# Moving GpSimd's residual copies and the norms' small operations ahead of the step size's corrections

### What does this kernel compute?

```python
h = concat([patches(x) + pos, emb[rosa(x_txt)]])        # 196 + 128 tokens
x = layernorm(h)                                        # norm 0
xp, z = split(x @ W_in); xp = silu(xp)
dt = softplus((xp @ W_x)[..., :48] @ W_dt + b_dt)       # the step size
# per token: state = exp(dt*A)*state + (dt*xp)*B ; ys = sum over states(state*C)
m = x + ((ys + D_skip*xp) * silu(z)) @ W_out
h = h + layernorm(m) * gamma + beta                     # norm 1
h = h + ffn(layernorm(h))                               # norm 2; ffn is tanh GELU
```

### Which lines change?

`h_post` gets two buffers, by the parity of the batch element. GpSimd's list of operations within a step is put in another order: the residual copies go from unit 5 to unit 3, the text copy and the first correction (`th - corr`) from unit 6 to unit 5, norm 2 from unit 7 to unit 6 and ahead of the second correction (`relu + corr`), norm 0 from unit 8 to unit 7 and ahead of the sum that makes `dt`. The other engines' code is the same.

```diff
@@ -160,7 +160,7 @@
         img = sb("img", [P, 2, IMGW])
         h = sb("h", [P, 2, 3, C])
         xn = sb("xn", [P, 2, 3, C])
-        h_post = sb("h_post", [P, 3, C])
+        h_post = sb("h_post", [P, 2, 3, C])
         x_post = sb("x_post", [P, 3, C])
         res = sb("res", [P, 3, C])
         xn2 = sb("xn2", [P, 3, C])
@@ -325,9 +325,9 @@
         place = big[:, NE:2 * NE].bitcast(I32)
         txt = obuf[:, 0, 0, 0:NTXT].bitcast(I32)
         best = xn2[:, :, 0:NTXT]
-        best_i = h_post[:, 0, 0:NTXT].bitcast(I32)
-        row_base = h_post[:, 1, 0:NTXT].bitcast(I32)
-        rows_f = h_post[:, 2, 0:NTXT]
+        best_i = h_post[:, 0, 0, 0:NTXT].bitcast(I32)
+        row_base = h_post[:, 0, 1, 0:NTXT].bitcast(I32)
+        rows_f = h_post[:, 0, 2, 0:NTXT]
         none_f = x_post[:, 0, 0:NTXT]
         wx_raw = th[:, 0, 0:KD * (R + 2 * NS)].rearrange("p (k n) -> p k n", k=KD)
         pos_id = small[:, 0:2].bitcast(I32)
@@ -566,38 +566,39 @@
                                                 bounds_check=V - 1, oob_is_err=False).then_inc(emb_in, 16)
                     if j == 3 and s.behind:
                         norm(c, 1)
+                    if j == 3 and s.scan:
+
+                        wait_alone(pool, xn_done, b.count(3, 3))
+                        if s.out:
+                            wait_alone(pool, h2_done, c.count(1, 0))
+                        nc.gpsimd.tensor_tensor(h_post[:, b.par], h[:, b.par], beta[:, None, :].broadcast_to([P, 3, C]),
+                                                ALU.add).then_inc(h_posted, 1)
+                        nc.gpsimd.tensor_copy(x_post[:], xn[:, b.par]).then_inc(x_posted, 1)
                     if j == 4 and s.behind:
                         wait_alone(pool, mixed_done, c.count(3, 3))
                         nc.gpsimd.tensor_tensor(xn2[:], xn2[:], gamma[:, None, :].broadcast_to([P, 3, C]), ALU.mult)\
                             .then_inc(scaled, 1)
                         wait_alone(pool, scaled, c.count(1, 1))
-                        nc.gpsimd.tensor_tensor(res[:], xn2[:], h_post[:], ALU.add).then_inc(h2_done, 1)
-                    if j == 5 and s.scan:
-
-                        wait_alone(pool, xn_done, b.count(3, 3))
-                        if s.behind:
-                            wait_alone(pool, h2_done, c.count(1, 1))
-                        nc.gpsimd.tensor_tensor(h_post[:], h[:, b.par], beta[:, None, :].broadcast_to([P, 3, C]), ALU.add)\
-                            .then_inc(h_posted, 1)
-                        nc.gpsimd.tensor_copy(x_post[:], xn[:, b.par]).then_inc(x_posted, 1)
-                    if j == 6 and s.front:
+                        nc.gpsimd.tensor_tensor(res[:], xn2[:], h_post[:, c.par], ALU.add).then_inc(h2_done, 1)
+                    if j == 5 and s.front:
                         wait_alone(pool, emb_in, f.count(16, 16))
                         wait_alone(pool, h_posted, b.count(1, 1))
                         nc.gpsimd.tensor_copy(h[:, f.par, 2, :], txt_emb[:]).then_inc(txt_copied, 1)
-                    if j == 6 and s.ahead:
+                    if j == 5 and s.ahead:
 
                         wait_alone(pool, sp_act, a.count(4, 3))
                         nc.gpsimd.tensor_tensor(corr[:], th[:, 0:KD], corr[:], ALU.subtract).then_inc(sp_fix, 1)
+                    if j == 6 and s.behind:
+                        norm(c, 2)
+                    if j == 6 and s.ahead:
                         wait_alone(pool, sp_fix, a.count(2, 1))
                         nc.gpsimd.tensor_tensor(corr[:], relu[:], corr[:], ALU.add).then_inc(sp_fix, 1)
-                    if j == 7 and s.behind:
-                        norm(c, 2)
+                    if j == 7 and s.front:
+                        norm(f, 0)
                     if j == 7 and s.ahead:
                         wait_alone(pool, sp_act, a.count(4, 4))
                         wait_alone(pool, sp_fix, a.count(2, 2))
                         nc.gpsimd.tensor_tensor(dt[:], dt[:], corr[:], ALU.add).then_inc(dt_done, 1)
-                    if j == 8 and s.front:
-                        norm(f, 0)
                     if j == 8 and s.ahead:
                         for k in range(KD):
                             wait_alone(pool, u_saved[k], a.count(16, 0))
```

### Where does the old version spend its time?

The page is one execution under the profiler, slowest core; times in us unless marked ns, Lnnn a source line. Parts: engine busy times, 40 slices in busy tenths (PEclk is TensorE's granted clock), DMA queues, the critical chain, the costliest instruction groups (busy, mean ns, idle before and its releaser), DMA issues.

```text
span 4649.4 us, 63715 instructions
## 1 busy us (share of the span) xinstructions
PE 3573.8 (77%) x16165; PEld 2087.0 (45%) x16165; DVE 3848.3 (83%) x3768; ACT 3361.2 (72%) x6023; POOL 3753.8 (81%) x2786
## 2 busy tenths in 40 slices
PE   3677877877877877877877877877877877877876
PEld 2344544444444444444444444444444444444444
DVE  6788888888888888888888888888888888888885
ACT  1677777777777777777777777777777777777774
POOL 2788888888888888888888888888888888888884
PEclk9688888888888888888888888888888888888877
DMA  2332332332332332332332332332332322322320
GB/s 58 120 111 93 107 110 93 107 110 88 112 110 87 112 110 83 116 110 83 116 106 85 118 106 86 118 105 86 119 101 90 119 96 95 119 98 93 113 86 20
DMA packets 187983, 464.56 MB, mean 100 GB/s; under 512 B 23701, under 2 KB 97236, under 8 KB 187952
## 3 DMA queue, kind: packets, MB, share of 16 engines
q1 hardware_dynamic: 182352, 463.54, 29.8%
q0 software_dynamic: 5600, 0.67, 0.1%
HBM read 388.14 MB, written 82.18 MB: 101 GB/s over the span
## 4 chain that ended last, share of the span: by engine, by line
PE 31%; issue 21%; DVE 17%; POOL 16%; ACT 12%; DMA 1%; DVEq 1%; POOLq 1%; ACTq 0%; SPq 0%
PE work L801 12%; DVE states L994 10%; PE y_ps L788 6%; POOL big L539 6%; PE y_ps L823 4%; ACT states L635 4%; ACT xn L642 4%; DVE big L1004 3%; POOL corr L590 3%; PE work L815 2%; POOL h_post L580 2%; POOL xn L571 2%; PE y_ps L787 2%; ACT L739 2%; PE work L808 2%
## 5 line engine op out<-in xcount | busy, mean ns | idle before, releaser
L994 DVE TENSOR_TENSOR_SCAN states<-states,big 128x972 f32<-128x972 f32 x1024 | 2236.6, 2184 | 597.5 <-ACT states L635 556.9
L539 POOL TENSOR_TENSOR big<-big,bcr 128x972 f32<-128x972 f32 x1024 | 2302.3, 2257 | 441.8 <-DVE states L994 294.7
L635 ACT ACTIVATE states<-big,A 128x324 f32<-128x324 f32 x3072 | 1463.5, 523 | 284.7 <-DVE big L1004 282.8
L1004 DVE TENSOR_TENSOR big<-states,bcr 128x972 f32<-128x972 f32 x1024 | 1192.7, 1165 | 80.4
L788 PE MATMUL y_ps<-big,fold 128*32 128x324 f32 x6144 | 955.2, 492 | 365.0 <-DVE big L1004 365.0
L801 PE MATMUL work<-xT,w_in 96*128 96x324 f32 x1536 | 632.8, 561 | 190.8 <-ACT xz L651 189.7
L788 PEld LDWEIGHTS y_ps<-big,fold 128*32 128x32 f32 x6144 | 185.3, 112 | 860.4 <-DVE big L1004 509.8
L801 PEld LDWEIGHTS work<-xT,w_in 96*128 96x128 f32 x1536 | 347.2, 242 | 494.7 <-ACT xz L651 226.0
L801 PE MATMUL work<-x2T,w 96*128 96x324 f32 x1536 | 491.6, 465 | 0.6 <-ACT x2T L670 0.6
L815 PE MATMUL work<-ident,xn 98*96 98x98 f32 (+1 forms) x768 | 144.7, 330 | 424.1 <-ACT xn L642 403.3
L823 PEld LDWEIGHTS y_ps<-w,gT 128*128 128x128 f32 x1536 | 379.0, 267 | 26.0 <-issue 12.2
(11 more groups left out here) (129 smaller groups left out, 4520.2 us busy)
## 6 DMA issues: line engine op xcount, KB each, us to landing
big<-dt_blocks SPq DMA_DIRECT2D x256, 486.0 KB, 4.9
big<-u_blocks SPq DMA_DIRECT2D x256, 486.0 KB, 4.8
bcr<-bc_rows SPq DMA_DIRECT2D x128, 648.0 KB, 4.8
img<-img_dram SPq DMA_DIRECT2D x64, 588.0 KB, 3.7
u_blocks<-u SPq DMA_DIRECT2D x192, 162.0 KB
dt_blocks<-dt SPq DMA_DIRECT2D x192, 161.5 KB
out_dram<-obuf SPq DMA_DIRECT2D x64, 147.0 KB
out_dram<-obuf SPq DMA_DIRECT2D x64, 96.0 KB
```

What stands on the lines that cost most here:

```text
L539: nc.gpsimd.tensor_tensor(rows3(dBx[:, r, :]), rows3(u_rep[:, chunk, :]), bcr[:, b.par, 0, q, None, :].broadcast_to([P, ROWS, NTOK]), ALU. ...
L635: last = nc.scalar.activation(states[:, buf, t], dt_rep[:, chunk, t], ACT.Exp, scale=A[:, e, q:q + 1])
L994: nc.vector.tensor_tensor_scan(states[:, buf, 0:UNIT], states[:, buf, 0:UNIT], dBx[:, j % DRIVES, :], 0.0, ALU.mult, ALU.add).then_inc(sca ...
L1004: nc.vector.tensor_tensor(rows3(prod[:, r, :]), rows3(states[:, buf, 0:UNIT]), bcr[:, b.par, 1, q, None, :].broadcast_to([P, ROWS, NTOK]), ...
```

### What were the times without the change?

| quantity | value |
|---|---|
| measured time, median | 4647.06 us |
| the profiled execution's own time; its span | 4651.15 us; 4649.4 us |
| VectorE (DVE) busy | 3848.3 us (83%) |
| GpSimd (POOL) busy | 3753.8 us (81%) |
| TensorE (PE) busy; mean granted clock | 3573.8 us (77%); 0.835 |
| ScalarE (ACT) busy | 3361.2 us (72%) |
| one scan, VectorE | 2184 ns x1024 |
| one drive, GpSimd | 2257 ns x1024 |
| one decay activation, ScalarE (three per unit) | 523 ns x3072 |
| a norm's four small operations on GpSimd, first start to last end | 1.77 us (2316.04 to 2317.81) |

### Faster or slower?

New time over old: 0.961, so faster.

The changed kernel took 4468.12 us in the median of four runs (4467.65 to 4472.19), the kernel before 4647.12 us beside it: a ratio of 0.961, 95% interval 0.9598 to 0.9623. That is 179 us less, 2.9 us for each of some 62 steady steps. The prediction was 4477 us. The mean granted TensorE clock is 0.835 in both profiled executions, yet TensorE's busy time for the same 16165 matmuls rose from 3573.8 to 3663.0 us; what the clock's place in the step added to the difference or took from it was not separated.

What follows compares the result with a forecast made beforehand. A chain through ScalarE, GpSimd and TensorE sets the pace where the change acts; afterwards ScalarE binds. Gaining 2.74 us times some 62 batches is 170 us: 4647 - 170 = 4477 us, between 4430 and 4555.

Steps and rivals of the forecast that it cites:

- The cap: Before norm 2's normalisation: ScalarE's two decays end at 2338.75, after the shift at about 2337.0, so ScalarE binds; gain 2.74 us.
- The new wait: GpSimd, before the first correction's subtraction: it waits because ScalarE writes the correction only by 2330.64.
- the arrival: Norm 2's shift on GpSimd: ready at about 2337.0 instead of 2341.4, counted from the residual sum's end at 2326.0.
- Idle time for the copies: GpSimd's residual copies (1.41 + 0.66 us) go into waits: 1.86 us before the scaling product, 1.16 us one drive earlier.
- The cost: End of GpSimd's step: dt about 1.9 us later (2345.6 for 2343.7), u unchanged; every drive still ends before its scan.
- its rival: Next batch's first drives wait for delayed dt and u transfers, absorbing the gain: about 4765 us; slower given 0.04.
- off the chain: Norm 0 (front norm): its shift moves from 2347.8 to about 2343.4, without being on the pace-setting chain.
- The term of 2.74 us: ScalarE's idle time before norm 2's shift, wholly gained per batch: times some 62 batches, 170 us.
- waits of about 8 us per step after this point: VectorE, after the place where the change acts: its waits sum to about 8 us per batch, so it can follow.

### Why was the prediction right, and which of its sizes were off?

**Main cause.** The gain is the end of ScalarE's wait for norm 2's shift. That wait, in the group that holds norms 1 and 2, fell from 241.3 to 21.8 us over the run, and the kernel from 4647.12 to 4468.12 us. With norm 2 alone put back behind the second correction and a drive, the kernel took 4628.51 us and the wait was 197.9 us again. With the norms' new order alone, the copies and the first correction left in their old places, it took 4476.45 us, the same as the whole change within the spread (4466.40 to 4487.34).

**ScalarE, not GpSimd, sets the gain's limit.** The prediction capped the gain at ScalarE's 2.74 us of idle time in one step, though it saw the shift arriving 4.4 us earlier. The cap held as a mechanism: the shift is ready 1.6 us before ScalarE's two decays end, and norm 2's scaling follows them without a gap. The parts do not add: with the residual copies alone moved the kernel took 4544.32 us (104 us less), with the norms alone moved 4476.45 us (172 us beside its own 4648.05), with both 179 us less.

**The new wait and the arrival.** The prediction expected GpSimd to stall on ScalarE's correction and the shift to come about 11.0 us after the residual sum. It comes 10.4 us after it (9.2 to 11.0 in the steady steps), where it was 15.3 us. In the step read closely the stall is 1.58 us; over the run it is 117.6 us in 62 occurrences, one of which, 21.2 us, is not of the steady steps.

**Idle time for the copies.** The prediction expected the residual copies to fit into GpSimd's waits ahead of norm 1's scaling product. They do: the wait before that product shrank, from 1.86 to 0.87 us in the steps shown, and it still waits for ScalarE. But for the total this was not needed: with the copies in their old place and the norms moved the kernel took 4476.45 us.

**The cost and its rival.** The prediction let `dt` come 1.9 us later and `u` stay, and named as the way to a loss that the next element's drives would then wait for transfers. Measured from the end of the residual sum, `dt` ends 19.0 us later instead of 17.7 (1.3 us more) and `u` 23.4 instead of 24.2. The transfers did come later: from the end of `u` to the first drive on it is 14.0 us (2329.01 to 2343.03) instead of 12.0 us (2350.21 to 2362.23) in the kernel before:

```profile
2347.92 2.29 POOL L605 TENSOR_TENSOR u<-xz,dt 128x972 f32<-128x972 f32 x1 [0.17 <-issue]
...
2362.23 4.49 POOL L539 TENSOR_TENSOR big<-big,bcr 128x972 f32<-128x972 f32 x2 [1.75 <-DMA big<-u_blocks]
```

Counted from the end of `dt` it is 18.4 us after the change and 18.5 us before it: one queue stores and reloads `dt` ahead of `u`, so in these steps the drives follow `dt`, though `u` ends earlier. GpSimd's wait for these transfers grew from 140.3 to 262.2 us over the run. Yet the rival's loss did not come, since VectorE hardly waits for a drive: 37.7 us before and 29.9 us after, over the whole run, of which one wait at the start makes 24.4 and 28.2 us. GpSimd's lead of three units leaves room for such a delay; no run tried it with less.

**Norm 0, off the chain.** The prediction moved norm 0's shift up "off the chain" and gave it no price. It is off the chain only because it was moved. With it back in its old place the kernel took at least 4542.30 us, 74 us more: in program order ScalarE comes to norm 0 before the hidden layer's products, and once norm 2 is early, a late norm 0 is the next thing that holds it. That dependence was missing from the prediction's reading, though not from its time.

**The size.** The gain was 179 us, for 170 forecast, but two errors of size stand behind that. The term of 2.74 us was read from one step, and the steps of the kernel before alternate: the step ahead of it waits 4.47 us for norm 2's shift, and so on in turn through the steady loop. In the longer-waiting steps TensorE's last four `dt` products ahead of norm 1 take 2.53 us and not 1.46 us, and with norm 1's scaling GpSimd's chain to the shift starts later in the step. Two steps of the kernel before, the one ahead and the one read:

```profile
2247.73 2.53 PE L808 MATMUL work<-dt_rows,w_dt 48*128 48x324 f32 x4
2272.40 1.43 ACT L642 ACTIVATE xn<-res,shift,rstd 128x192 f32<-128x192 f32 x3 [4.47 <-POOL shift L528]
...
2317.46 1.46 PE L808 MATMUL work<-dt_rows,w_dt 48*128 48x324 f32 x4
2341.49 1.42 ACT L642 ACTIVATE xn<-res,shift,rstd 128x192 f32<-128x192 f32 x3 [2.74 <-POOL shift L528]
```

So the mean wait was about 3.6 us. And of the wait that went, 219.5 us in the group of norms 1 and 2 or 3.5 us per step, only 2.9 us per step paid. That the two errors nearly cancel is luck. ScalarE's ledger, in us: norms 1 and 2 -219.5, norm 0 -108.6 (125.2 to 16.6), hidden products +97.8 (147.6 to 245.4), gate copies +25.8 (149.9 to 175.7), decays +13.2 (282.8 to 296.0). The sum is -191, against 182 us less idle time in all (span less busy time: 1288.2 and 1106.0). By these sums norm 0's wait turned into a wait of much the same length for TensorE at the hidden products, and some 39 us came back before gate copies and decays. Why those two grew was not tried.

**What the wait of VectorE says.** The prediction held that VectorE could follow because it has waits of about 8 us per step after this point. Its wait for ScalarE's decays fell from 556.9 to 396.3 us, 161 us of the 179, with the same scans and products done.

The Trainium skill, Perfetto Trace Analysis, section Optimization Strategies, says to work on the engines that hold up the critical path when TensorE idles for others. The trace agrees: TensorE's wait for the normalised data before its turns fell from 403.3 to 169.3 us, by moving work on GpSimd that became no shorter.

### What carries over to other kernels?

In an in-order engine, move small operations that another engine waits for ahead of large ones that are needed later, and read the gain from the waiting engine's idle time, not from how much earlier the operation ends. Two changes that relieve the same wait need not add: price each against what is left of the wait. After one norm is early, ask what the waiting engine comes to next in its own program order; here a second norm, worth at least 74 us, would have held it. And read a wait in several steps in a row before it is multiplied by their number: here it was 2.74 and 4.47 us in turn.

### What did the runs show of the hardware that was not expected?

TensorE's idle time just ahead of norm 2's turn (the transposes of the scaled data) was cut from 5.13 to 1.84 us in the steps shown, but the slow clock behind it stayed. Stretches of the step before the change (stretch, length, busy time of PE, PEld, DVE, ACT, POOL, granted clock, DMA share, GB/s):

```profile
2337.00:2342.90 5.90, 0.75 (x6) 0.15 (x6) 5.41 (x5) 3.16 (x7) 5.49 (x7) 0.68 0.00 0
2342.90:2346.00 3.10, 3.04 (x11) 1.62 (x12) 1.65 (x2) 2.13 (x6) 3.03 (x2) 0.50 0.07 13
```

And of the step after:

```profile
2309.00:2314.00 5.00, 4.84 (x30) 2.88 (x28) 4.86 (x11) 4.95 (x7) 4.28 (x2) 1.00 0.27 76
2314.00:2319.00 5.00, 1.30 (x6) 0.20 (x6) 4.41 (x8) 4.99 (x11) 4.69 (x7) 0.65 0.11 44
2319.00:2322.00 3.00, 2.83 (x11) 1.49 (x12) 3.00 (x3) 1.96 (x6) 2.77 (x4) 0.50 0.00 0
2322.00:2325.00 3.00, 3.00 (x6) 0.89 (x6) 2.90 (x3) 1.70 (x4) 2.82 (x3) 0.50 0.00 0
2325.00:2328.00 3.00, 3.00 (x14) 1.51 (x12) 1.86 (x2) 1.07 (x3) 3.00 (x2) 0.87 0.17 45
2328.00:2331.00 3.00, 2.75 (x14) 1.78 (x11) 1.65 (x1) 2.34 (x6) 3.00 (x2) 1.00 0.42 119
```

TensorE was busy for 1.30 of the 5.00 us ahead of the turn; then the granted clock is 0.50, the 1.2 GHz level, through the turn and the sums, and the hidden layer's first eight products take 3.19 us in this step where the next eight, at the higher level, take 2.45 us:

```profile
2324.23 3.19 PE L802 MATMUL work<-x2T,w 96*128 96x324 f32 x8
2327.35 0.75 PE L789 MATMUL y_ps<-big,fold 128*32 128x324 f32 x6
2328.03 2.45 PE L802 MATMUL work<-x2T,w 96*128 96x324 f32 x8
```

The clock rises at another place from step to step: over the steady steps of the changed kernel the first eight take 2.45, about 2.7 and about 3.2 us in turn, while the turn itself takes 1.31 us each time.

The Trainium skill, TensorE: Matmul & The Clock Gate, section What's actually happening, states that the slow level is the default and that activity lifts it; the rows agree, as a stretch with little work comes first. This slow work stands on the chain of work that ended last, in the steps shown before and after, and no run here took the turn's part of it away.
